# Second LayerNorm's mean and variance moved from VectorE to ScalarE row sums, with new orders and banks, in a graph-attention block

### What does this kernel compute?

```python
# x: [32, 256, 256], H = 4 heads, F = O = 256; adj: [256, 256]
def _gat_heads(x, adj, W, a):
    Wh = jnp.einsum('bnf,hfo->bhno', x, W)
    f1 = jnp.einsum('bhno,ho->bhn', Wh, a[:, :O])
    f2 = jnp.einsum('bhno,ho->bhn', Wh, a[:, O:])
    e = f1[:, :, :, None] + f2[:, :, None, :]
    e = jnp.where(e > 0, e, LEAKY_ALPHA * e)
    e = jnp.where(adj[None, None] > 0, e, NEG_INF)
    attn = jax.nn.softmax(e, axis=-1)
    return jnp.einsum('bhnm,bhmo->bhno', attn, Wh)
...
h = jax.nn.elu(_gat_heads(enc_inputs, adj, W_heads, a_heads))
h = jnp.transpose(h, (0, 2, 1, 3)).reshape(B, N, -1)
out = jax.nn.elu(_gat_heads(h, adj, W_out[None], a_out[None])[:, 0])
ffn = jnp.maximum(out @ w1 + b1, 0.0) @ w2 + b2
y = ffn + out
gnn = (y - mean(y)) / jnp.sqrt(var(y) + 1e-5) * ln_gamma + ln_beta      # first LayerNorm
z = x + gnn
result = (z - mean(z)) / jnp.sqrt(var(z) + 1e-5)                        # second LayerNorm
```

### What does the change do?

ScalarE takes mean and variance of the second LayerNorm for all chunks but (3, 1): a first pass over the chunk in PSUM writes a scaled copy beside it and sums the row, which gives minus the mean over 16 (ROOT_O = 16); a second pass squares x/16 minus mean/16 and sums, which gives the variance. The shift is then formed with the factor 16 instead of -1. The orders of all engines behind the head of the kernel, and the bank table from tile ('wh', 1, 0) on, are new; the work of the other stages is the same.

```diff
+    ROOT_O = math.isqrt(O)
+    STATS2_BY_ACT = ((0, 0), (0, 1), (1, 0), (1, 1), (2, 0), (2, 1), (3, 0))
...
+        def stats2_out(g, c):
+
+            by_act = (g, c) in STATS2_BY_ACT
+            chunks_to = [(a, b) for a in range(G) for b in range(NC) if (a, b) <= (g, c)]
+            return sq2_done if by_act else mv2_done, sum(((a in STATS2_BY_ACT) == by_act) for a in chunks_to)
...
             def rstd2(g, c):
                 n, at = norm_step(g, c)
-                pool.wait_ge(mv2_done, NC * g + (c + 1 if g == G - 1 else NC))
+                pool.wait_ge(*stats2_out(g, c if g == G - 1 else NC - 1))
...
-            residual(2), o_lo(1), rstd1(0, 0), o_lo(2), out_res(2), rstd1(1, 0), residual(3), rstd2(0, 0)
...
+            o_lo(0), out_res(0), out_res(1), o_lo(1), rstd1(0, 0), out_res(2), o_lo(2), rstd1(1, 0), rstd2(0, 0)
             rstd2(1, 0), rstd1(2, 0), rstd1(3, 0), rstd1(3, 1), rstd2(2, 0), rstd2(3, 0), rstd2(3, 1)
...
-            ffn_out(0, 1), transpose2(3), g_open(1), ffn_in(1), attend_out(3), r_open(1, 0), ffn_out(1, 0)
-            r_open(1, 1), ffn_out(1, 1), g_open(2), ffn_in(2), r_open(2, 1), g_open(3), ffn_in(3), r_open(2, 0)
-            ffn_out(2, 0), ffn_out(2, 1), r_open(3, 0), ffn_out(3, 0), r_open(3, 1), ffn_out(3, 1)
...
+            g_open(1), ffn_in(1), attend_out(3), r_open(1, 0), ffn_out(1, 0), r_open(1, 1), ffn_out(1, 1), g_open(2)
+            ffn_in(2), g_open(3), ffn_in(3), r_open(2, 1), r_open(2, 0), ffn_out(2, 0), ffn_out(2, 1), r_open(3, 0)
+            ffn_out(3, 0), r_open(3, 1), ffn_out(3, 1)
...
+            def sum2(g, c):
+
+                act.wait_ge(ln1_done, NC * g + c + 1)
+                ps = bank[BANK["r", g, c]]
+                nc.scalar.activation(ps[:, O:2 * O], ps[:, 0:O], ACT.Identity, scale=-1.0 / (O * ROOT_O),
+                                     accum_out=mv2[:, g, c, 0:1]).then_inc(sum2_done, 1)
+
+            def square2(g, c):
+
+                act.wait_ge(sum2_done, STATS2_BY_ACT.index((g, c)) + 1)
+                ps = bank[BANK["r", g, c]]
+                nc.scalar.activation(ps[:, O:2 * O], ps[:, 0:O], ACT.Square, scale=1.0 / ROOT_O,
+                                     bias=mv2[:, g, c, 0:1], accum_out=mv2[:, g, c, 1:2]).then_inc(sq2_done, 1)
...
-            o_exp(2), norm2(3), o_neg(2), pt2_hi(3), g_hi(1), o_hi(2), o_exp(3), o_neg(3), o_hi(3), out_res(3)
-            g_hi(2), g_hi(3), norm_out(0, 0), norm_out(0, 1), norm_out(1, 0), norm_out(1, 1), norm_out(2, 0)
-            norm_out(2, 1), norm_out(3, 0)
...
+            exps2(3), o_exp(2), norm2(3), o_neg(2), pt2_hi(3), o_hi(2), g_hi(1), sum2(0, 0), o_exp(3), o_neg(3)
+            square2(0, 0), sum2(0, 1), o_hi(3), out_res(3), square2(0, 1), g_hi(2), sum2(1, 0), sum2(1, 1), g_hi(3)
+            square2(1, 0), square2(1, 1), norm_out(0, 0), norm_out(0, 1), norm_out(1, 0), norm_out(1, 1), sum2(2, 0)
+            sum2(2, 1), square2(2, 0), square2(2, 1), sum2(3, 0), square2(3, 0), norm_out(2, 0), norm_out(2, 1)
+            norm_out(3, 0)
...
             def aggr2(g, c):
-                dve.wait_ge(bn2_done, NC * g + c + 1)
+                dve.wait_ge(bn2_done, stats2_out(g, c)[1])
                 nc.vector.bn_aggr(mv2[:, g, c, :], bn2[:, g, c, :]).then_inc(mv2_done, 1)
...
             def shift(g, c):
                 n, at = norm_step(g, c)
                 dve.wait_ge(rs2_done, n)
-                nc.vector.scalar_tensor_tensor(out=shift2[:, g, at], in0=mv2[:, g, at, 0], scalar=-1.0,
+                scalar = float(ROOT_O) if (g, c) in STATS2_BY_ACT else -1.0
+                nc.vector.scalar_tensor_tensor(out=shift2[:, g, at], in0=mv2[:, g, at, 0], scalar=scalar,
                                                in1=rs2[:, g, at], op0=ALU.mult, op1=ALU.mult).then_inc(shift2_done, 1)
...
-            o_elu(2), aggr1(0, 1), pt2_lo(3), scale1(0, 0), scale1(0, 1), add_res(0, 0), g_lo(1), add_res(0, 1)
-            stats2(0, 0), stats2(0, 1), aggr2(0, 0), stats1(1, 0), o_elu(3), stats1(1, 1), aggr1(1, 0), aggr2(0, 1)
-            aggr1(1, 1), scale1(1, 0), o_lo(3), scale1(1, 1), add_res(1, 0), add_res(1, 1), g_lo(2), stats2(1, 0)
-            stats2(1, 1), shift(0, 0), aggr2(1, 0), aggr2(1, 1), g_lo(3), stats1(2, 0), stats1(2, 1), aggr1(2, 0)
-            shift(1, 0), aggr1(2, 1), scale1(2, 0), stats1(3, 0), scale1(2, 1), aggr1(3, 0), add_res(2, 0)
-            add_res(2, 1), stats1(3, 1), stats2(2, 0), aggr1(3, 1), scale1(3, 0), stats2(2, 1), add_res(3, 0)
-            aggr2(2, 0), aggr2(2, 1), stats2(3, 0), scale1(3, 1), aggr2(3, 0), add_res(3, 1), shift(2, 0)
-            stats2(3, 1), aggr2(3, 1), shift(3, 0), norm_out(3, 1)
+            o_elu(2), aggr1(0, 1), pt2_lo(3), scale1(0, 0), add_res(0, 0), g_lo(1), scale1(0, 1), add_res(0, 1)
+            stats1(1, 0), o_elu(3), stats1(1, 1), aggr1(1, 0), aggr1(1, 1), scale1(1, 0), o_lo(3), scale1(1, 1)
+            add_res(1, 0), add_res(1, 1), g_lo(2), g_lo(3), shift(0, 0), stats1(2, 0), aggr1(2, 0), stats1(2, 1)
+            aggr1(2, 1), scale1(2, 0), shift(1, 0), stats1(3, 0), scale1(2, 1), add_res(2, 0), aggr1(3, 0)
+            add_res(2, 1), stats1(3, 1), aggr1(3, 1), scale1(3, 0), add_res(3, 0), scale1(3, 1), add_res(3, 1)
+            shift(2, 0), stats2(3, 1), aggr2(3, 1), shift(3, 0), norm_out(3, 1)
```

More of the change, by code:

```diff
@@ L1 @@
+import math
 from contextlib import ExitStack
@@ L192, in gat_block @@
         shift1_done, norm1_done, gx_done, lx_done = (sem(f"{s}") for s in ("shift1_done", "norm1_done", "gx_done", "lx_done"))
+        sum2_done, sq2_done = sem("sum2_done"), sem("sq2_done")
         last_ln2 = [sem(f"last_ln2_{c}") for c in range(NC)]
@@ L454, in rstd2 @@
                 nc.gpsimd.tensor_tensor(rs2[:, g, at], ve2[:, g, at], minus_half[:, at], ALU.pow).then_inc(rs2_done, 1)
[L456 to L462, removed]
-            residual(2), o_lo(1), rstd1(0, 0), o_lo(2), out_res(2), rstd1(1, 0), residual(3), rstd2(0, 0)
+            wheads_lo(1), wheads_lo(2), wheads_lo(3), xt_lo(1), xt_hi(2), xt_lo(2), wout_hi(0), wout_hi(1)
+            wout_lo(0), norm(0, 0), norm(0, 1), norm(0, 2), xt_hi(3), xt_lo(3), norm(0, 3), wout_lo(1), wout_lo(2)
+            norm(1, 0), norm(1, 1), wout_lo(3), bias_rows(0), h_lo(0, 0), h_lo(0, 1), h_lo(0, 2), u2_lo(), w12_hi()
+            norm(1, 2), w12_lo(0), residual(0), residual(1), bias_rows(1), h_lo(0, 3), norm(1, 3), norm(2, 0)
+            norm(2, 1), h_lo(1, 0), h_lo(1, 1), norm(2, 2), norm(2, 3), residual(2), h_lo(1, 2), h_lo(1, 3)
+            norm(3, 0), h_lo(2, 0), h_lo(2, 1), h_lo(2, 2), bias_rows(2), norm(3, 1), norm2(0), h_lo(2, 3)
+            norm(3, 2), residual(3), norm(3, 3), w12_lo(1), h_lo(3, 0), norm2(1), h_lo(3, 1), h_lo(3, 2), norm2(2)
+            o_lo(0), out_res(0), out_res(1), o_lo(1), rstd1(0, 0), out_res(2), o_lo(2), rstd1(1, 0), rstd2(0, 0)
             rstd2(1, 0), rstd1(2, 0), rstd1(3, 0), rstd1(3, 1), rstd2(2, 0), rstd2(3, 0), rstd2(3, 1)
@@ L671, in _ @@
             project_a(2, 1), project_a(3, 1), project_b(2, 0), project(0, 1), a_rows(4), project(0, 2), f_rows(0)
[L672 to L690, removed]
@@ L691, in _ @@
-            g_open(0), scores2(3), ffn_in(0), attend_out(2), r_open(0, 1), r_open(0, 0), ffn_out(0, 0)
-            ffn_out(0, 1), transpose2(3), g_open(1), ffn_in(1), attend_out(3), r_open(1, 0), ffn_out(1, 0)
-            r_open(1, 1), ffn_out(1, 1), g_open(2), ffn_in(2), r_open(2, 1), g_open(3), ffn_in(3), r_open(2, 0)
-            ffn_out(2, 0), ffn_out(2, 1), r_open(3, 0), ffn_out(3, 0), r_open(3, 1), ffn_out(3, 1)
+            project_b(3, 0), project(0, 3), f_rows(1), f_turned(0), f2_spread(0, 0), f2_spread(0, 1)
@@ new lines, in _ @@
+            f2_spread(0, 2), project(1, 0), f2_spread(0, 3), project(1, 1), project(1, 2), f_turned(1)
+            f2_spread(1, 0), project(1, 3), f2_spread(1, 1), project(2, 0), transpose(0, 0), transpose(0, 1)
+            project(2, 1), transpose(0, 2), attend(0, 0), project(2, 2), attend(0, 1), attend(0, 2), project(2, 3)
+            project(3, 0), f2_spread(1, 2), transpose(0, 3), project(3, 1), transpose(1, 0), transpose(1, 1)
+            attend(0, 3), f_rows(2), attend(1, 0), attend(1, 1), f2_spread(1, 3), project(3, 2), f_turned(2)
@@ new lines, in _ @@
+            transpose(1, 2), project_out(0, 0, 0), project_out(0, 0, 1), f2_spread(2, 0), f2_spread(2, 1)
+            f2_spread(2, 2), f2_spread(2, 3), project_out(0, 0, 2), attend(1, 2), project_out(0, 1, 0)
+            project_out(0, 1, 1), project(3, 3), project_out(0, 1, 2), transpose(1, 3), transpose(2, 0)
+            project_out(0, 0, 3), project_out(0, 1, 3), f_rows(3), attend(1, 3), attend(2, 0), project_out(1, 1, 0)
+            f_turned(3), transpose(2, 1), project_out(1, 1, 1), transpose(2, 2), transpose(2, 3)
@@ new lines, in _ @@
+            project_out(1, 0, 0), scores2(0), f2_spread(3, 0), project_out(1, 0, 1), attend(2, 1), attend(2, 2)
```

(89 more changed lines are left out.)

### What did one profiled run look like?

The page is one execution under the profiler, slowest core; times in us unless marked ns, Lnnn a source line. Parts: engine busy times, 40 slices in busy tenths (PEclk is TensorE's granted clock), DMA queues, the critical chain, the costliest instruction groups (busy, mean ns, idle before and its releaser), DMA issues. The chain is left out here.

```text
span 120.5 us, 2598 instructions; the slowest of 8 cores (119.9 to 120.6 us)
## 1 busy us (share of the span) xinstructions
PE 109.8 (91%) x804; PEld 103.8 (86%) x804; DVE 94.6 (78%) x312; ACT 99.1 (82%) x258; POOL 83.5 (69%) x99
## 2 busy tenths in 40 slices
PE   5999799999999999999999999999999999999100
PEld 5888588889989989999999999999999999999000
DVE  6789879999999667687778547586764889999971
ACT  4543889998899999999999999999999985656040
POOL 6539574699999959664967369466646953796570
PEclk9999999999999999999999999999999999999985
DMA  3999888100300000000000000000000000002205
GB/s 92 195 292 309 273 226 245 37 3 0 87 0 0 5 0 3 0 3 5 0 3 0 5 0 0 0 0 5 0 0 0 0 8 0 3 0 84 90 2 172
DMA packets 3513, 6.47 MB, mean 54 GB/s; under 512 B 406, under 2 KB 1452, under 8 KB 3372
## 3 DMA queue, kind: packets, MB, share of 16 engines
q1 hardware_dynamic: 3460, 6.30, 18.4%
q10 hardware_dynamic: 40, 0.02, 0.1%
HBM read 5.27 MB, written 1.05 MB: 52 GB/s over the span
## 5 line engine op out<-in xcount | busy, mean ns | idle before, releaser
L400 POOL TENSOR_TENSOR ht_lo<-elu_w,ht_hi 128x512 fp32r<-128x512 f32 x15 | 19.2, 1290 | 8.2 <-ACT ht_hi L699 5.4
L385 POOL TENSOR_TENSOR att<-att,inv 128x512 f32<-128x512 f32 x16 | 16.4, 1040 | 8.9 <-DVE inv L1059 8.8
L593 PE MATMUL bank<-wo_hi,ht_hi 128*128 128x258 f32 x64 | 18.7, 292 | 0.0
L482 PE MATMUL bank<-pt_hi,proj_hi 128*128 128x256 f32 x64 | 18.3, 286 | 0.0
L593 PE MATMUL bank<-wo_lo,ht_hi 128*128 128x258 f32 x64 | 18.1, 283 | 0.0
L482 PE MATMUL bank<-pt_hi,proj_lo 128*128 128x256 f32 x64 | 18.1, 282 | 0.0
L482 PE MATMUL bank<-pt_lo,proj_hi 128*128 128x256 f32 x64 | 18.0, 282 | 0.0
L593 PE MATMUL bank<-wo_hi,ht_lo 128*128 128x258 f32 x64 | 18.0, 282 | 0.0
L764 ACT ACTIVATE att<-att,negmax 128x256 f32<-128x256 f32 x32 | 16.1, 527 | 0.0
L1051 DVE CUSTOM_DVE_ANT_0 att<-bank,mask 128x256 f32<-128x256 f32 x32 | 12.0, 420 | 2.5 <-ACT bank L754 2.5
L754 ACT ACTIVATE bank<-bank,f1c 128x256 f32<-128x256 f32 x32 | 12.9, 469 | 0.2
(11 more groups left out here) (147 smaller groups left out, 369.0 us busy)
## 6 DMA issues: line engine op xcount, KB each, us to landing
x_buf<-in_x_t SPq DMA_DIRECT2D x4, 256.0 KB, 7.4
raw_a<-in_w_heads SPq DMA_DIRECT2D x4, 256.0 KB, 5.8
raw_b<-in_w_out SPq DMA_DIRECT2D x1, 1024.0 KB, 6.9
x_buf<-in_x_rows SPq DMA_DIRECT2D x4, 256.0 KB, 6.9
...
```

Of the source, the lines that this page charges most:

```text
L385: nc.gpsimd.tensor_tensor(att[:, s, :, :], att[:, s, :, :], inv[:, s, :].unsqueeze(2).broadcast_to([P, NC, N]), ALU.mult).then_inc(probs_d ...
L400: nc.gpsimd.tensor_tensor(flat(ht[1][:, s, :, :]), elu_w[:, (i - 1) % ELU_SLOTS, :], flat(ht[0][:, s, :, :]), ALU.subtract).then_inc(h_lo_ ...
L482: mm = nc.tensor.matmul(ps, lhs(a, i), rhs(b, i), start=(start and i == 0 and j == 0), stop=(last_stop and i == n - 1 and j == 2))
L593: mm = nc.tensor.matmul(ps[:, 0:OX], ht[s][:, slot, oc, mc * P:(mc + 1) * P], wo[t][:, k, :], start=(k == 0 and j == 0), stop=(k == KC - 1 ...
```

### How fast was the old version?

| | us |
|---|---|
| time, median of 2 runs | 123.0 (122.34 and 123.65) |
| profiled execution, its own time | 122.43 |
| its span (slowest core; the cores 119.9 to 120.6) | 120.6 |
| PE busy | 109.8 (91%) |
| PE weight loads busy | 103.8 (86%) |
| ACT (ScalarE) busy | 99.1 (82%) |
| DVE (VectorE) busy | 94.6 (78%) |
| POOL (GpSimd) busy | 83.5 (69%) |

### What happened to the run time?

The kernel needs nearly the same time, 0.46% less.

| | before | changed |
|---|---|---|
| time, median | 123.14 us (42 runs) | 122.46 us (43 runs) |
| ratio to before | | 0.9954, 95% interval 0.9935 to 0.9974 |
| profiled execution | 122.43 us | 122.68 us |
| spans of the 8 cores | 119.9 to 120.6 us | 119.8 to 120.7 us |
| DVE / ACT busy | 94.6 / 99.1 us | 92.8 / 105.5 us |

A gain of 0.46%, about 0.57 us. The two profiled executions do not show it in their totals: the execution's time is the slowest of 8 cores, and which core is slow changes from run to run. The last line of the table shows it well: measured from TensorE's last matmul, the stretch has the same length on all 8 cores, within 0.03 us, and it is 0.59 us shorter.

What follows compares the result with a forecast made beforehand. TensorE was taken to bound the kernel up to about 112 us, VectorE after that. Profiled 122.43 us less 0.25 (tail) less 0.3 (TensorE) plus 0.4 (orders or run variation) gave 122.3 us, range 120.9 to 123.9.

Steps and rivals of the forecast that it cites:

- TensorE is the pace up to 112 us, so new orders and banks have nothing to win there: From 12 to 112 us TensorE's only recorded waits are 0.5 and 0.2 us; a bank taken too early can add some.
- Four of the seven pairs lie where TensorE gates, so they become idle time: Ahead of 110 us TensorE gates the next chunk, so removing four pairs of about 0.41 us statistics mostly leaves VectorE idle.
- The last residual addition starts 1.0 us earlier: In VectorE's saturated tail, removing three statistics at 0.34 us plus aggregations moves this start from 115.53 to about 114.5 us.
- Of the 1.0 us, 0.25 reaches the end, since ScalarE's shift of image 2 blocks VectorE: Image 2's shift, ready near 115.65 us, precedes the last statistics on VectorE, which start at 115.75 instead of 116.05.
- GpSimd's root for chunk (3,0) comes ahead of the last one and sets the end: In the tail, this root ends near 116.6 us, the last root at 117.4; last normalization starts 117.4 instead of 117.63.
- Earlier operands let TensorE end 0.3 us earlier: At TensorE's last products, operands arriving earlier may bring a little: 0.3 us off.
- 0.4 us for new orders: Allowance added to the forecast time for what the new orders may cost or the run may vary: 0.4 us.
- the slow case: Squaring passes wait for their sums' reads: five passes cost 0.2 us more each, new orders lose 0.5 us, giving 124.0 us.

### Why was the prediction right, and which of its terms were not?

**The main cause, first.** The kernel became 0.46% faster (about 0.57 us) because three of the seven pairs of statistics, those of chunks (2,0), (2,1) and (3,0), left VectorE's saturated queue behind TensorE's last matmul. From that matmul to the start of the last normalization it took 6.02 us before and 5.43 us after, on every one of the 8 cores. With only these three pairs moved, in the old orders and banks, the interval was 5.43 us and the time 0.9938 of before (0.9914 to 0.9962).

**"TensorE is the pace up to 112 us, so new orders and banks have nothing to win there": held.** The trace before shows it waiting 0.7 us in all from 12 to 112 us, the one after 1.0 us, and the cores of one execution differ by as much. With the new orders and banks but all statistics on VectorE, the middle core took 0.13 us more (0.05 to 0.21), and with the move in the old orders and banks it took 0.54 us less (0.45 to 0.62). The times of these two kernels (0.9982 and 0.9995 of before) do not tell them apart.

**"Four of the seven pairs lie where TensorE gates, so they become idle time": held for their places, not as a rule.** Left on VectorE where the old order had them, they cost nothing of the gain. Put back into the new order, behind the residual addition of chunk (0,1) and ahead of the ELU and low part of image 3, the same four pairs made TensorE wait 0.47 us for that low part, and the middle core took 0.8 us more than in the changed kernel. The old order has the pairs of image 0 ahead of the same ELU, but there they start 0.8 us ahead of the first statistics of chunk (1,0), which wait for TensorE anyway (102.87 and 103.63 us); in the new order that time is gone, as the addition ends at 103.31 and those statistics start at 103.44. Early work on VectorE is free where VectorE would have waited for TensorE, and not merely because it lies ahead of 110 us.

**"The last residual addition starts 1.0 us earlier": the direction held, the size was 0.8 us.** Behind TensorE's last matmul it stood at 3.91 us before and at 3.11 us after. Part of the time that the statistics took comes back as VectorE's wait for itself: the addition of chunk (3,1) needs that chunk scaled, and it starts 0.57 us behind the scaling both before (114.96 and 115.53) and after (113.98 and 114.55), though the aggregation that stood between them is gone. For (3,0) that distance shrank from 0.71 to 0.55 us, by less than the 0.34 us of the statistics taken out of it.

**"Of the 1.0 us, 0.25 reaches the end, since ScalarE's shift of image 2 blocks VectorE": this term was mis-sized; 0.59 us arrived.** I priced every ScalarE pass like the accumulating exponential of the trace, 0.50 us and one every 0.49 us, so that the passes of image 2 ended 3.0 us behind the last matmul. Two things were shorter: the first addition of image 2 ended earlier, so the passes began 0.70 us behind the matmul instead of 0.85, and a pass took less. The sum, with immediate scale and no bias operand, shows 0.37 us, and passes started 0.37 to 0.46 us apart; the last of image 2 ended 2.55 us behind the matmul, and GpSimd's root 3.59 us. My sum had VectorE wait 0.7 us for it. From the last addition to the statistics of (3,1) it is 0.59 us, against 0.52 before, so 0.07 us of that wait came true. For 256 elements that is an estimate of 0.40 us for the sum and 0.49 us for the square; the trace shows 0.37 and 0.42 to 0.46 us, the same ordering at somewhat less.

**"GpSimd's root for chunk (3,0) comes ahead of the last one and sets the end": held, and it is most of why 0.8 us became 0.59.** VectorE's last aggregation ended 0.75 us earlier than before (4.34 and 5.09 us behind the last matmul), but GpSimd took it up 0.24 us after its end instead of 0.08, so 0.16 us was lost there. One more ScalarE pass of 0.37 us ahead of the sum of (3,0) moved the last normalization 0.40 us later (5.83 us behind the last matmul) with VectorE's part where it was, and the time was 0.9997 of before (0.9963 to 1.0031). Giving (3,0) back to VectorE did not help either: 5.69 us, since VectorE then ended later.

**"Earlier operands let TensorE end 0.3 us earlier": did not happen.** The last matmul started at 111.41 us before and 111.56 us after, in the mean of the cores, one execution each. The spans leave no room for it either: with the move in the old orders the middle core took 0.54 us less, where the interval behind the last matmul gives 0.59, and with the new orders alone it took 0.13 us more.

**The sum.** For the tail it took off 0.25 us where 0.59 arrived. It took off 0.3 us for TensorE that did not come, and added 0.4 us for new orders that cost about 0.1. The last two errors cancel; the first stays. By its own terms the forecast gain was 0.15 us, and the measured one is 0.57 us. That 122.3 us lies close to the measured 122.46 is luck: the sum started from one profiled execution of before, 122.43 us, where the median of 42 runs is 123.14. Two of its smaller sums are loose as well: three statistics at 0.34 us each are 1.0 us without the three aggregations that it names beside them, and the terms of the slow case (five times 0.2 us, and 0.5 us) lead from 122.3 to 123.8 us and not to 124.0.

**The way to end slower** that was named (each square waiting for the read of its own sum) did appear, in chunk (3,0) alone: its sum starts at 114.10, its square at 114.61, 0.51 us apart where the passes of image 2 start 0.37 to 0.46 us apart. With two chunks interleaved (sum, sum, square, square) the read is hidden behind the other chunk's pass.

**Open.** The times of a kernel lie 1.7 to 2.5 us above the span of its slowest core, by kernel, and no trace shows what is in between. For the move with the old orders the spans fell by 0.54 us while the ratio of the times was 0.9995 (0.9961 to 1.0028); whether its time gains as much as its span is not settled by these runs.
